# Eight slots of x, extremes by pairs, and early loads and codes at the borders of a five-stage convolution kernel

**Trace summary.** One profiled execution on the slowest core, in us unless ns is written; L12 is line 12 of the kernel. 1 busy time (PEld: TensorE's weight loads), 2 busy tenths in 40 slices (PEclk: granted clock), 3 DMA queues, 4 the chain that ended last, 5 costly groups with the idle time before them and its releaser, 6 DMA issues.

```text
span 2690.8 us, 106611 instructions
## 1 busy us (share of the span) xinstructions
PE 1385.5 (51%) x48290; PEld 800.7 (30%) x48290; DVE 1942.7 (72%) x1471; ACT 1432.0 (53%) x1187; POOL 106.5 (4%) x175
## 2 busy tenths in 40 slices
PE   0000037787778577777888888873222222222222
PEld 0000025555455322224555555541010011010010
DVE  8999969787777889996888888986444454444454
ACT  0000027666666588887999999973333333333332
POOL 0000002010111100000000000000000000000000
PEclk9999999898998899998999999995565665565665
DMA  9999979999999678885999999989999999999999
GB/s 392 425 425 425 425 320 411 428 427 412 400 394 400 262 258 283 289 293 161 260 262 259 263 262 261 262 290 376 430 430 430 429 430 429 429 429 430 429 430 409
DMA packets 147631, 972.73 MB, mean 362 GB/s; under 512 B 12944, under 2 KB 13200, under 8 KB 86928
## 3 DMA queue, kind: packets, MB, share of 16 engines
q1 hardware_dynamic: 126864, 745.85, 73.5%
q10 hardware_dynamic: 20736, 226.50, 20.0%
HBM read 670.31 MB, written 301.99 MB: 361 GB/s over the span
## 4 chain that ended last, share of the span: by engine, by line
DMA 52%; PE 18%; DVE 18%; issue 6%; ACT 5%; SPq 1%; DVEq 0%; ACTq 0%; POOL 0%; POOLq 0%
DMA arena<-x 25%; DMA arena<-ints 24%; PE psum L920 7%; DVE arena L667 6%; DVE arena L641 3%; DVE arena L712 3%; PE psum L930 3%; PE psum L906 3%; DMA out<-arena 2%; DVE col L494 2%; PE psum L971 2%; ACT arena L795 2%; ACT arena L757 2%; PE psum L966 2%; PE psum L967 2%
## 5 line engine op out<-in xcount | busy, mean ns | idle before, releaser
L906 PE MATMUL psum<-arena,diag_pair 32*64 32x384 f16 x18432 | 424.7, 337 | 486.8 <-DVE arena L512 375.3
L862 ACT ACTIVATE arena<-psum,col 128x1536 f32<-128x1536 f32 x192 | 301.4, 1627 | 563.0 <-PE psum L937 483.5
L937 PE MATMUL psum<-arena,pw_mat 128*128 128x384 f16 x768 | 238.3, 468 | 625.6 <-DVE arena L627 554.9
L743 ACT ACTIVATE arena<-psum 128x1536 int16<-128x1536 f32 (+1 forms) x384 | 430.5, 1128 | 190.4 <-PE psum L906 135.3
L906 PEld LDWEIGHTS psum<-arena,diag_pair 32*64 32x64 f16 x18432 | 298.5, 109 | 612.8 <-issue 413.2
L627 DVE TENSOR_SCALAR arena<-arena,col 128x6144 int16<-128x6144 int16 x48 | 90.2, 1880 | 438.1 <-DMA arena<-ints 438.1
L920 PE MATMUL psum<-arena,diag 32*32 32x384 f16 x27648 | 367.7, 328 | 38.1 <-ACT arena L743 27.7
L920 PEld LDWEIGHTS psum<-arena,diag 32*32 32x32 f16 x27648 | 300.7, 88 | 146.3 <-issue 126.0
L494 DVE TENSOR_REDUCE col<-arena 128x1 f32<-128x3072 f32 x96 | 321.7, 3353 | 29.8 <-DMA arena<-x 29.4
L712 DVE TENSOR_TENSOR arena<-arena 128x3072 f32<-128x3072 f32 x96 | 318.0, 3352 | 15.9 <-ACT arena L862 15.9
L826 ACT ACTIVATE arena<-psum,col 128x1536 int16<-128x1536 f32 x192 | 313.8, 1634 | 20.6 <-PE psum L930 13.6
(11 more groups left out here) (84 smaller groups left out, 950.3 us busy)
## 6 DMA issues: line engine op xcount, KB each, us to landing
arena<-x SPq DMA_DIRECT2D x282, 1536.0 KB, 29.3
arena<-ints SPq DMA_DIRECT2D x144, 1536.0 KB, 10.8
out<-arena ACTq DMA_DIRECT2D x96, 1536.0 KB, 14.5
ints<-arena ACTq DMA_DIRECT2D x48, 1536.0 KB, 11.8
ints<-arena SPq DMA_DIRECT2D x192, 384.0 KB, 6.2
pww<-pw_w SPq DMA_DIRECT2D x1, 128.0 KB, 2.2
eye_sb<-eyes SPq DMA_DIRECT2D x1, 80.0 KB, 2.2
dwwq<-dw_q SPq DMA_DIRECT2D x1, 45.0 KB, 2.0
```

Of the source, the lines that this page charges most:

```text
L743: nc.scalar.activation(dst, psum[:, bank:bank + banks, 0:TE], ACT.Copy, scale=BITS_ONE).then_inc(evacuated, 1)
L862: nc.scalar.activation(dst, src, ACT.Relu, bias=obias, scale=oscale).then_inc(p5_relu, 1)
L906: last = nc.tensor.matmul(dst.rearrange("p (r w) -> p r w", w=W), diag_pair[i * QUAD:(i + 1) * QUAD, 3 * m + kw, :], four_apart(img1_f16, ...
L937: last = nc.tensor.matmul(psum[:, bank + j, 0:TE], pw_mat[:, 1, :], src, start=True, stop=True)
```

**Old kernel.**

| What | Value |
|---|---|
| Median of 3 runs (lowest to highest) | 2695.45 us (2694.83 to 2703.31) |
| The profiled execution's own time, its span | 2692.56 us, 2690.8 us |
| Busy share of the span: PE, PEld, DVE, ACT, POOL | 51%, 30%, 72%, 53%, 4% |
| The chain that ended last: DMA, PE, DVE, issue, ACT | 52%, 18%, 18%, 6%, 5% |
| Loads of x: count, size, issue to landing | 282, 1536.0 KB (1.57 MB), 29.3 us |
| VectorE extremes: on a chunk (L521, L524), on a pair (L663, L667) | 3353, 3378 ns; 1758, 1748 ns |
| VectorE code of a pair in stage four (L641); pointwise matmul there (L930) | 1074 ns; 388 ns |
| GpSimd copy of one border row, at 865.81 and at 887.48 us | 0.34 us, 3.34 us |
| VectorE busy in 1820 to 1825 and in 1825 to 1830 us | 2.94 us, 0.00 us |

**Reference program.**

```python
def fake_quant(x, bits):
    qmax = float(2 ** (bits - 1) - 1)
    scale = jnp.maximum(jnp.max(jnp.abs(x)) / qmax, 1e-08)
    q = jnp.clip(jnp.round(x / scale), -qmax - 1.0, qmax) * scale
    return x + jax.lax.stop_gradient(q - x)

def qconv(x, w, b, groups, pad):
    xq = fake_quant(x, 8)
    wq = fake_quant(w, 4)
    y = jax.lax.conv_general_dilated(xq, wq, (1, 1), [(pad, pad), (pad, pad)], feature_group_count=groups, ...)
    return y + b[None, :, None, None]

y = qconv(x, w1, b1, groups=C, pad=1)      # depthwise 3x3
y = qconv(y, p1, pb1, groups=1, pad=0)     # pointwise
y = jax.nn.relu(y)
y = qconv(y, w2, b2, groups=C, pad=1)      # depthwise 3x3
y = qconv(y, p2, pb2, groups=1, pad=0)     # pointwise
return jax.nn.relu(y) + x
```

**Modification.** The ring of x has eight slots in the first two stages, so 8 loads of 96 of stage two are kept over from stage one where 6 were; their loops go through two images at a time, as 8 divides 24 blocks and not 12. The accumulators of the first convolution's extremes hold a pair of steps where they held a chunk, and VectorE takes the extremes pair by pair; the last two steps of stages two and four are taken singly. At the border from stage three to four the first codes (`quant4(0, 0)`) are made ahead of the scale that the ReLU needs. At the border from stage four to five the loads of the first three chunks of ints2 are issued ahead of the last store of stage four, and the last stage's ring of x gets a sixth slot of its own. The diff is cut to its core; quant2, evac and store1 change their counts only.

```diff
+    XS1 = 8
     NX = NB * NQ
+    NQ2 = 2 * NQ
+    NL = NB // 2
...
-        xring = [view(k * XW, XW, F32) for k in range(XS)]
-        RING1_AT = XS * XW
+        xring = [view(k * XW, XW, F32) for k in range(XS1)]
+        RING1_AT = XS1 * XW
         img1_int, img1_f16, rows1 = ring_at(RING1_AT, RING1)
         STAGE1_AT = RING1_AT + RING1 // 2
         stage1 = [view(STAGE1_AT + k * YW, YW, I16) for k in range(3)]
         ACC1_AT = STAGE1_AT + 3 * YW
-        acc1 = [view(ACC1_AT + k * YW, YW, I16) for k in range(2)]
+        HW = YW // 2
+        acc1 = [view(ACC1_AT + k * HW, HW, I16) for k in range(2)]
...
-        xring5 = [view(X5_AT + k * XW, XW, F32) for k in range(XS - 1)] + [view(3 * YW, XW, F32)]
+        xring5 = [view(X5_AT + k * XW, XW, F32) for k in range(XS)]
...
+            for m in range(NQ2):
+                if m >= XS1:
+                    sp.wait_ge(p1_reduced, m - (XS1 - 1))
+                load_x(xring[m % XS1], x_mid[0, m // NQ], m % NQ).then_inc(p1_in[m % XS1], 16)
+            with sp.Fori(1, NL - 1) as n:
+                for m in range(NQ2):
+                    sp.wait_ge(p1_reduced, NQ2 * n + (m - (XS1 - 1)))
+                    load_x(xring[m % XS1], x_mid[n, m // NQ], m % NQ).then_inc(p1_in[m % XS1], 16)
+            for m in range(NQ2):
+                sp.wait_ge(p1_reduced, NX - NQ2 + m - (XS1 - 1))
+                if m < NQ:
+                    load_x(xring[m % XS1], x_ch[NB - 1], m).then_inc(p1_in[m % XS1], 16)
+                else:
+                    load_x(xring[m % XS1], x_ch[0], (m - NQ2 + XS1) % NQ).then_inc(p1_in[m % XS1], 16)
+            def load2(n, m):
+                p, b = divmod(m - XS1, BPP)
                 if b < 2:
-                    sp.wait_ge(p2_quant_dve, 2 * NPASS1 * i + (2 * p + b + 1))
+                    sp.wait_ge(p2_quant_dve, 4 * NPASS1 * n + (2 * p + b + 1))
                 else:
-                    sp.wait_ge(p2_quant_act, NPASS1 * i + (p + 1))
-                load_x(xring[q % XS], i, q).then_inc(p2_in[q % XS], 16)
+                    sp.wait_ge(p2_quant_act, 2 * NPASS1 * n + (p + 1))
+                load_x(xring[m % XS1], x_two[n, m // NQ], m % NQ).then_inc(p2_in[m % XS1], 16)
+            for m in range(XS1, NQ2):
+                load2(0, m)
+            with sp.Fori(1, NL) as n:
+                for m in range(NQ2):
+                    load2(n, m)
...
+                if last and c == NCH - 1:
+                    for d in range(3):
+                        sp.wait_ge(p4_quant, 2 * NCH * (NB - 1) + 2 * (NCH - 3 + d) + 2)
+                        sp.wait_ge(p4_stored[d], 64)
+                        load_y2(ints2, 0, d)
                 store2(i, c)
-                if last and c < XS - 1:
+                if last:
                     load_x5(0, c)
...
-            sp.wait_ge(p4_conv, NS)
-            load_x5(0, XS - 1)
             for k in range(3):
                 sp.wait_ge(p4_stored[k], 64 * (NC // 3))
-            for c in range(3):
-                load_y2(ints2, 0, c)
...
+            with dve.Fori(0, NX // XS1) as n:
...
+            def quant2(n, m):
...
-            def highest(i, c, stage, acc, counted, evac, head_evac, first=False):
-                dve.wait_ge(evac, NSTEP * i + (SPC * c + SPC + head_evac))
+            def pair_of(stage, u):
+                c, h = divmod(u, 2)
+                return stage[c % 3].rearrange("p (g n) -> p g n", g=NT)[:, :, 2 * h * TE:(2 * h + 2) * TE]
+            NPAIR = NSTEP // 2
+            def single_steps(pairs, counted, evacs, head_evac, stage, acc):
+                dve.wait_ge(counted, pairs)
+                high, low = (a.rearrange("p (g n) -> p g n", g=NT) for a in acc)
+                nc.vector.tensor_tensor(high[:, :, 0:TE], high[:, :, 0:TE], high[:, :, TE:2 * TE], ALU.max)
+                nc.vector.tensor_tensor(low[:, :, 0:TE], low[:, :, 0:TE], low[:, :, TE:2 * TE],
+                                        ALU.min).then_inc(counted, 1)
+                for s in range(2):
+                    for evac in evacs:
+                        dve.wait_ge(evac, NS - 1 + s + head_evac)
+                    dve.wait_ge(counted, pairs + 1 + s)
+                    step = stage[(NCH - 1) % 3].rearrange("p (g t n) -> p g t n", g=NT, t=SPC)[:, :, SPC - 2 + s, :]
+                    nc.vector.tensor_tensor(high[:, :, 0:TE], high[:, :, 0:TE], step, ALU.max)
+                    nc.vector.tensor_tensor(low[:, :, 0:TE], low[:, :, 0:TE], step, ALU.min).then_inc(counted, 1)
+            def extremes2(n, u, first=False):
+                dve.wait_ge(p2_evac, 2 * NSTEP * n + (2 * u + 2 + HEAD2_EVAC))
                 if not first:
-                    dve.wait_ge(counted, NCH * i + c)
-                nc.vector.tensor_tensor(acc[0], stage[c % 3] if first else acc[0], stage[c % 3], ALU.max)
-            def lowest(c, stage, acc, counted, first=False):
-                nc.vector.tensor_tensor(acc[1], stage[c % 3] if first else acc[1], stage[c % 3],
-                                        ALU.min).then_inc(counted, 1)
-            def dve_chunk2(i, c, first=False, last=False):
-                for q in (2 * c + 3, 2 * c + 4):
-                    if q % BPP == 2:
-                        continue
-                    if q < NQ:
-                        quant2(i, q)
-                    elif not last:
-                        quant2(i + 1, q - NQ)
-                highest(i, c, stage1, acc1, p2_stats, p2_evac, HEAD2_EVAC, first and c == 0)
-                lowest(c, stage1, acc1, p2_stats, first and c == 0)
+                    dve.wait_ge(p2_stats, 2 * NPAIR * n + u)
+                high, low = (a.rearrange("p (g n) -> p g n", g=NT) for a in acc1)
+                pair = pair_of(stage1, u)
+                nc.vector.tensor_tensor(high, pair if first else high, pair, ALU.max)
+                nc.vector.tensor_tensor(low, pair if first else low, pair, ALU.min).then_inc(p2_stats, 1)
+            def dve_pair2(n, u, first=False, last=False):
+                m = u + BPP - 1
+                if u and m % BPP != BPP - 1 and m < NQ2:
+                    quant2(n, m)
+                if u:
+                    extremes2(n, u - 1, first and u == 1)
+                elif not first:
+                    extremes2(n - 1, 2 * NPAIR - 1)
+                if m >= NQ2 and not last:
+                    quant2(n + 1, m - NQ2)
             quant2(0, 0)
             quant2(0, 1)
-            for c in range(NCH):
-                dve_chunk2(0, c, first=True)
-            with dve.Fori(1, NB - 1) as i:
-                for c in range(NCH):
-                    dve_chunk2(i, c)
-            for c in range(NCH):
-                dve_chunk2(NB - 1, c, last=True)
+            for u in range(2 * NPAIR):
+                dve_pair2(0, u, first=True)
+            with dve.Fori(1, NL - 1) as n:
+                for u in range(2 * NPAIR):
+                    dve_pair2(n, u)
+            for u in range(2 * NPAIR):
+                dve_pair2(NL - 1, u, last=True)
+            single_steps(NPAIR * NB - 1, p2_stats, [p2_evac], HEAD2_EVAC, stage1, acc1)
             def conv_max(k, v, acc, counted, shift):
-                dve.wait_ge(counted, NC if k == 1 else 2 * NC)
-                n = acc[0].shape[1] // NT // 2
+                dve.wait_ge(counted, NPAIR * NB + 2)
+                n = TE // 2
                 both = (ALU.max, ALU.min)
                 runs = [a.rearrange("p (g n) -> p g n", g=NT) for a in acc]
-                while n >= RUN // 8:
-                    for r, op in zip(runs, both):
-                        last = nc.vector.tensor_tensor(r[:, :, 0:n], r[:, :, 0:n], r[:, :, n:2 * n], op)
-                    link(last)
-                    n //= 2
+                for r, op in zip(runs, both):
+                    last = nc.vector.tensor_tensor(r[:, :, 0:n], r[:, :, 0:n], r[:, :, n:2 * n], op)
+                link(last)
                 for m, op in enumerate(both):
-                    last = nc.vector.tensor_reduce(cand[:, m * NT:(m + 1) * NT], runs[m][:, :, 0:2 * n], AX.X, op)
+                    last = nc.vector.tensor_reduce(cand[:, m * NT:(m + 1) * NT], runs[m][:, :, 0:n], AX.X, op)
                 link(last)
...
+            quant4(0, 0)
+            scale_of(2)
+            link(nc.vector.tensor_scalar(rscale2, requant[:, 2:3], BITS_ONE, None, ALU.mult))
+            link(nc.vector.tensor_scalar(rbias2, pwb[:, 0:1], ainv[:, 2:3], None, ALU.mult))
+            link(nc.vector.tensor_scalar(rbias2, pw_shift[:, 0:1], requant[:, 2:3], rbias2, ALU.mult, ALU.add))
+            combine(2, wscale[:, 1:2]).then_inc(scale_ready, 1)
...
-            quant4(0, 0)
...
-            highest4(NB - 1, NPAIR - 1)
-            lowest4(NPAIR - 1)
+            single_steps(NPAIR * NB - 1, p4_stats, [p4_evac_dve, p4_evac_rest], HEAD4_EVAC, stage2, acc2)
...
+            act.sem_inc(p4_relu, HEAD4_RELU)
             act.wait_ge(scale_ready, 2)
-            act.sem_inc(p4_relu, HEAD4_RELU)
...
```

(119 more changed lines are left out.)

5 lines of the change are left out of this document (removed).

**Forecast.** The prediction took DMA as the limit where the change acts in stage two, and the last stage as DMA-bound. Its terms, 7.4 + 4 + 4 + 2 + 2.5 + 9.5 = 29 us, led from 2695 to about 2666 us, range 2652 to 2684.

**Outcome.** Faster: a run takes 0.69% less time than it did.

The changed kernel takes 2678.95 us in the median of four runs (2676.92 to 2681.77), the kernel before 2695.68 (2694.83 to 2703.31) on the same chip: a ratio of 0.9931, 95% interval [0.9919, 0.9943], 16.7 us less. The forecast was 2666 us. The profiled execution took 2681.77 us, the longest of the four; the one profiled before took 2692.56 us, less than any of the four runs of that kernel. So the two profiles lie only 10.8 us apart (their spans), not 16.7.

The account below looks back on a forecast made before the run.

Parts of the forecast that it names:

- The two loads: Stage two: two more slots keep two loads of x from stage one, 3.7 us each, 7.4 us together, all on the path.
- the filled gap: Stage two: the deeper ring may also fill the gaps behind the 0.98 DMA share, taken as 4 us.
- Extremes by pairs let codes pass earlier at the end of stage two: Compute-bound end of stage two: pairs halve the GpSimd border copy's block, about 4 us over the last two passes.
- VectorE's shorter end into stage three: Border from stage two to three: extremes by pairs shorten VectorE's end, but only about 2 us come out.
- The forecast's limit: Into stage three: stores and first load must follow each other, 6.50 + 9.72 us, from 922.3 ending near 939.
- First codes ahead of the scale: Border from stage three to four: first codes go ahead of the scale, about 2.5 us, estimated from VectorE and TensorE operations.
- Early loads into the last stage: Border into the last stage: loads ahead of the store and VectorE's shortened end let codes begin near 1821.5, 9.5 us.
- a shorter end of VectorE: End of stage four: operations on half a pair and one folding fewer shorten VectorE's end by about 3.5 us, an estimate.
- The way it might have ended slower: Eight loads in flight delay first-convolution stores, ScalarE and TensorE wait, 0.5 us in each of 32 passes: about 2705; slower 0.03.

**Why the prediction was right in direction and range, and 13 us too hopeful.**

The time fell from 2695.7 to 2679.0 us; 2666 was forecast. The main causes are two loads of x fewer in the second stage, whose pace one lagging DMA engine sets, and a last stage that begins earlier, because its first loads no longer stand behind the last store. With six slots instead of eight in the changed kernel it took 2690.2 us (11.2 more), and with the early loads put back behind the store 2686.9 us (7.9 more). A shorter way into stage three gave 6.5 us more, and a longer stage two took some 9 us back. That the sum still fell into the range is in part luck: a term of 4 us came to nothing, another turned into a loss, and one of 2 us was worth 6.5.

**The two loads (7.4 us) and the filled gap (4 us).** The size of the sum was right, 11.2 us by the run with six slots, but not the reason. The forecast took DMA for one resource at 427 GB/s. In the trace, fifteen of a load's 16 engines finish together and the sixteenth comes up to 25 us later in the old kernel and up to 38 us later in the changed one, and the code waits for it. What stage two lasts follows from when its last load lands; the last eviction, the copy of the last finished step out of PSUM, ends some 14 us later in each of these four kernels (single profiled executions, us):

```
kernel                                  last load lands   last eviction ends   between
six slots, extremes by chunks (before)      907.88             922.27            14.4
eight slots, by pairs (the change)          908.18             922.70            14.5
six slots, by pairs                         917.53             931.57            14.0
eight slots, by chunks                      899.60             913.63            14.0
```

Two slots more are worth 8.3 us of landing time with chunks and 9.4 us with pairs. The engine takes 6.07 us for a load and half a store; a load is two thirds of those bytes, so two loads are some 8.1 us (an estimate). At 427 GB/s one engine's sixteenth of a load takes the same 3.7 us as the whole load on sixteen, and so 7.4 us came out nearly right for the wrong reason. No gap was filled, and that 7.4 + 4 meets 11.2 is luck: the DMA share late in the stage went from 0.98 to 0.96 and its rate from 405 to 383 GB/s. That loads, not computing, hold the stage is shown by leaving out half of them: it fell from 556.6 to 458.2 us, and the lag to 0.65 us at most.

**Extremes by pairs let codes pass earlier at the end of stage two (4 us).** This step failed. Stage two became no shorter at all, 554.9 before and 556.6 us after, in spite of two loads fewer; with six slots and pairs it took 565.2, with eight slots and chunks 547.5. The forecast blamed GpSimd's border copies, which last as long as the VectorE operation beside them. Of the 48 copies of the stage, 18 took 1.9 to 3.5 us before and 30 took 0.35; after the change all 48 take 1.7 to 1.9 us, 87 us in all where it was 70. TensorE did wait for copies 19.8 us in all before, and after the change the profile lists no such wait. But loads still hold the passes, so other waits took the place of these: ScalarE's code stood idle 52.2 us for loads of x before and 67.1 us after, and its code at 892.83 waited 5.32 us for a load of which fifteen engines had ended at 856. Nor did the amount of VectorE's work matter: without the operations for the lowest values, stage two took 556.8 us and the kernel 2679.1.

Pairs go with a stage some 9 to 10 us longer, and with a slower engine: late in the stage loads landed 6.07 to 6.10 us apart in all four profiled executions with pairs and unsplit loads, and 5.90 in both with chunks. The whole kernel is as fast with chunks, 2678.9 us, as the way to stage three is 5.5 us longer with them. Why the engine's pace differs stays open: VectorE's amount of work is not the reason, and the run with chunks had both 6.09 and 5.90.

**VectorE's shorter end into stage three (2 us).** It gave 6.5 us: from the last eviction to the first codes 18.4 before, 11.9 after. The forecast's limit was mis-sized. It took 6.50 + 9.72 us for a store and a first load from the other border, but 9.72 there is the time until the first of three large loads into the last stage could be used; here store and first load took 5.13 and 6.60 us in the profile with six slots. Before, the first load landed at 933.95 and VectorE's scale came 6.7 us later; after the change the two end together (934.26 and 934.50 us).

**First codes ahead of the scale (2.5 us).** The forecast's own parts, 1.07 and three times 0.39 us, add up to 2.2. The first ReLU came 4.0 us after stage three where it came 5.7: 1.7 us. What follows is held by code of TensorE, which arrives in seven blocks of 16384 bytes, the last at 1242.7 us after the change and at 1247.3 before. Of the 7.9 us by which the first ReLU came earlier, 4.7 are left there, so nothing of this term is shown to reach the end of the stage.

**Early loads into the last stage (9.5 us, with 3.5 of them from a shorter end of VectorE).** It gave 7.7 us at the border: from the last eviction to the first codes 18.6 before and 10.9 after, where the forecast amounts to 9.1. The loads are out of the way, as the timeline of the changed kernel shows: they are issued at 1796.66, the first has landed at 1811.27, and the codes start at 1820.30, right behind VectorE's last scale.

```profile
1796.66 4.02 SPq L303 DMA_DIRECT2D arena<-ints  x3
...
1808.89 0.48 ACT L851 ACTIVATE arena<-psum 128x384 int16<-128x384 f32 x1
...
1820.12 0.27 DVE L721 TENSOR_SCALAR col<-col,pwb 128x1 f32<-128x1 f32 x1
1820.30 3.66 DVE L662 TENSOR_SCALAR arena<-arena,col 128x6144 int16<-128x6144 int16 x2
```

The mis-sized part is VectorE's end: its chain took 11.4 us behind the last eviction before and 10.9 after, 0.5 us less and not 3.5. The last stage then shifted as a whole, 859.8 and 859.7 us. What the forecast had not seen is that TensorE waits there for its last block of code. The timeline of the end of stage four, before and then after the change, shows the wait in brackets:

```profile
1810.70 0.46 PE L920 MATMUL psum<-arena,diag 32*32 32x384 f16 x15 [3.14 <-issue]
```

```profile
1807.54 0.55 PE L939 MATMUL psum<-arena,diag 32*32 32x384 f16 x15 [5.33 <-issue]
```

The block landed 1.5 us ahead of these matmuls in both, at 1809.15 and at 1806.09 us. The 2.2 us more are not shown to come from the early loads: with them put back behind the store the wait was 4.45 us, and in five other kernels that keep them early 3.41 to 4.24.

**The sum.** Between the two profiled executions, stage two began 1.3 us earlier, the three borders gave 6.5 + 1.7 + 7.7 = 15.9 us, stage two took back 1.7 and stage four 4.9, and the rest is 0.2: 10.8 us, as their spans say. Within stage two, the two loads are worth 8 to 9 us and what came with pairs costs 9 to 10. The medians lie 16.7 us apart; the other 6 us lie between each profiled execution and the median of its kernel, and no part of the kernel can be named for them. The forecast had 29 us, with 15.4 of it in stage two, where the balance is nil. The way it might have ended slower, stores of the first convolution delayed by eight loads in flight, did not come: a store landed 11.9 us after its issue, 11.8 before.

**What to carry to other kernels.**

A load has landed when its slowest engine has finished its part, so a DMA share of 0.96 to 1.01 can hide one engine that sets the pace; compare the first and the last landing of the same load before you price a change by bandwidth. A deeper ring then buys what it keeps off that engine, and none of the gaps. Work that is taken off an engine pays only at a place where the next stage waits for it, here the border and not the passes: in the passes a wait that was removed came back as a longer wait for loads.

**What the runs showed of the hardware.**

- One of 16 DMA engines fell behind by up to 38 us in stage two, where loads and stores fill DMA and TensorE works. In stage one, where loads alone fill DMA (425 to 427 GB/s) and TensorE is idle, all sixteen landed within 1.1 us, and in the last stage the sixteenth was at most 5 us behind. Its stores landed within about 7 us of the others' even when its loads were 36 us late. What slows it was not found.
- Splitting 14 of 88 loads into 120 and 8 partitions cost some 71 us (2750.3 against 2679.0): in the same window the engines stayed busy and moved 363 GB/s where they had moved 427.
- A GpSimd border copy lasts as long as the VectorE operation beside it: 3.34 us beside one on a chunk before the change, 1.74 us beside one on a pair after it, 0.34 us alone.
- TensorE waits for code where its loop ends: 3.1 to 5.3 us at the end of stage four, and the matmuls that waited start 1.4 to 1.6 us after a block of 16384 bytes has landed. The Trainium skill, page "Runtime: NRT & Kernel Launch", section "Instruction fetch mechanics", says that an engine's sequencer fetches its code in blocks of 16 KiB through a DMA queue of its own and that the cost is mostly hidden, unless a branch leads out of the code at hand; the block size agrees with the trace, and here, where a loop ends, the cost is not hidden.
